# Attention kernel on one core: second layernorm's normalisation moved from ScalarE to VectorE, table casts moved up within the step

**Profile.** One profiled execution on the slowest core, in us unless ns is written; L12 is line 12 of the kernel. 1 busy time (PEld: TensorE's weight loads), 2 busy tenths in 40 slices (PEclk: granted clock), 3 DMA queues, 4 the chain that ended last, 5 costly groups with the idle time before them and its releaser, 6 DMA issues.

```text
span 468.1 us, 18953 instructions
## 1 busy us (share of the span) xinstructions
PE 384.5 (82%) x8234; PEld 305.4 (65%) x8234; DVE 298.9 (64%) x912; ACT 266.2 (57%) x498; POOL 159.5 (34%) x241
## 2 busy tenths in 40 slices
PE   1998778669998777798777788878997499999996
PEld 0865555559997777655666677766765356777754
DVE  2588456435777767763554454753897888888853
ACT  2498654455668777496334242436877475766541
POOL 6138642540014444131001110413357055544444
PEclk9999888598999999999899898988999789999999
DMA  7941110100002233003000000001300000000001
GB/s 211 240 124 25 25 25 22 24 2 3 5 17 73 70 104 95 27 1 92 3 3 6 3 6 3 6 3 55 103 2 2 2 0 25 22 24 25 23 25 45
DMA packets 22611, 18.35 MB, mean 39 GB/s; under 512 B 2080, under 2 KB 18848, under 8 KB 22528
## 3 DMA queue, kind: packets, MB, share of 16 engines
q1 hardware_dynamic: 22528, 17.14, 13.4%
HBM read 13.47 MB, written 2.10 MB: 33 GB/s over the span
## 4 chain that ended last, share of the span: by engine, by line
PE 66%; DVE 14%; issue 9%; ACT 8%; DMA 2%; SPq 1%; DVEq 0%; ACTq 0%
PE banks L1349 6%; PE banks L1459 5%; PE banks L1515 5%; PE banks L1534 5%; PE banks L1367 4%; PE banks L1481 4%; PE banks L1429 4%; PE banks L1380 4%; PE banks L1170 3%; PE banks L1160 3%; PE banks L1264 3%; ACT region_a L547 3%; PE banks L1331 3%; PE banks L1332 3%; DVE region_a L1009 3%
## 5 line engine op out<-in xcount | busy, mean ns | idle before, releaser
L537 ACT ACTIVATE region_a<-banks 128x1024 f32<-128x1024 f32 (+2 forms) x49 | 38.2, 802 | 29.4 <-PE banks L1429 19.2
L511 POOL TENSOR_TENSOR region_a<-region_h 128x512 f32<-128x512 f32 x32 | 39.7, 1272 | 40.9 <-DVE region_h L1118 40.8
L537 ACT ACTIVATE region_h<-banks 128x512 f32<-128x512 f32 (+2 forms) x40 | 30.4, 776 | 33.5 <-PE banks L1160 16.6
L491 POOL COPY region_r<-region_x 32x256 f32<-32x256 f32 x64 | 25.2, 394 | 67.0 <-PE banks L1349 64.1
L520 POOL TENSOR_TENSOR x_res<-x_res,w_att 128x128 f32<-128x128 f32 x32 | 13.9, 456 | 91.7 <-DVE w_att L1030 91.7
L1022 DVE COPY region_t<-banks 64x1024 f32<-64x1024 f32 x16 | 19.6, 1228 | 39.6 <-PE banks L1481 38.3
L537 ACT ACTIVATE region_t<-banks 64x1024 f32<-64x1024 f32 x16 | 16.3, 1017 | 42.6 <-PE banks L1481 39.6
L1367 PE MATMUL banks<-region_r,region_a 64*64 64x64 f32 x1024 | 29.0, 225 | 11.9 <-issue 11.9
L1429 PE MATMUL banks<-shared,region_r 128*64 128x128 bf16 x1024 | 33.7, 220 | 6.0 <-issue 3.2
L1349 PE MATMUL banks<-region_h,region_r 64*64 64x64 f32 x1024 | 37.2, 217 | 0.5 <-issue 0.5
L1349 PEld LDWEIGHTS banks<-region_h,region_r 64*64 64x64 f32 x1024 | 34.3, 133 | 2.2 <-issue 2.2
(11 more groups left out here) (211 smaller groups left out, 948.1 us busy)
## 6 DMA issues: line engine op xcount, KB each, us to landing
x_res<-in_x SPq DMA_DIRECT2D x8, 256.0 KB, 8.3
region_h<-in_ctx SPq DMA_DIRECT2D x8, 256.0 KB, 3.9
region_a<-in_w_down_router SPq DMA_DIRECT2D x16, 128.0 KB, 3.1
region_t<-in_ctx SPq DMA_DIRECT2D x8, 256.0 KB, 3.4
out_x<-x_res SPq DMA_DIRECT2D x8, 256.0 KB, 2.3
region_t<-region_h SPq DMA_DIRECT2D x12, 128.0 KB, 2.4
region_t<-in_a_down SPq DMA_DIRECT2D x8, 128.0 KB, 3.0
region_t<-in_b_down SPq DMA_DIRECT2D x8, 128.0 KB, 2.9
```

The lines of the kernel that those rows point to most:

```text
L491: pool.tensor_copy(dst, src).then_inc(xbd_pool, 1)
L511: pool.tensor_tensor(h_s(k)[:, part], h1_s[:, part], h2_s[:, part], ALU.add).then_inc(ff["h"], 1)
L537: return act.activation(dst, src, ACT.Copy)
```

**Starting point.**

| what | value |
|---|---|
| median of 3 runs | 465.53 us (462.8 to 466.4) |
| profiled execution, its own time | 469.93 us |
| profiled execution, span | 468.1 us |
| TensorE (PE) busy over the span | 384.5 us, 82% |
| VectorE (DVE) busy | 298.9 us, 64% |
| ScalarE (ACT) busy | 266.2 us, 57% |
| GpSimd (POOL) busy | 159.5 us, 34% |
| 20 to 40 us: busy PE / DVE / ACT, granted clock | 18.64 / 15.70 / 16.60 us, 1.00 |
| 40 to 60 us: the same | 14.21 / 11.67 / 13.89 us, 0.91 |
| 60 to 80 us: the same | 15.97 / 11.61 / 9.46 us, 0.83 |
| 80 to 100 us: the same | 15.62 / 7.90 / 8.20 us, 0.66 |

**Reference program.**

```python
x = x + tanh(g_xattn[0]) * L0_xattn(layernorm(x), ctx, ctx)   # causal, one head of 128
x = x + tanh(g_ffn[0])   * L0_ffn(layernorm(x))               # kmoe up, gelu, kmoe down, top 2 of 64
x = x + tanh(g_xattn[1]) * L1_xattn(layernorm(x), ctx, ctx)
x = x + tanh(g_ffn[1])   * L1_ffn(layernorm(x))               # 4 experts as low-rank changes

def layernorm(x, eps=1e-05):
    m, v = mean(x), var(x)
    return (x - m) / sqrt(v + eps)

def kmoe(x_flat, W_router, A, B, ...):      # A_up, B_up are the "up tables"
    vals, idx = top_k(x_flat @ W_router.T, 2)
    Y = einsum('nkoi,nij,nkpj->nkop', A[idx], xs, B[idx])
```

**Patch.** The second layernorm's normalisation of chunk j - 4 leaves ScalarE's step and becomes four `tensor_scalar` instructions of VectorE, placed after the statistics and ahead of the copy of the values. VectorE's transposes of the same rows follow it directly, in step j for chunk j - 4 and no longer at the head of step j + 1. ScalarE's casts of the up tables move from the end of the step to behind the exponential, ahead of the copy of the projection (L583).

```diff
@@ ScalarE, attention_step @@
                     act.activation(prob_s(L, k), sm_s(L, k), ACT.Exp, scale=SCALE).then_inc(S["prob"], 1)
+                for n in UP_CASTS.get(j, ()) if L == 0 else ():
+                    if n == 0:
+                        act.wait_ge(up_raw_in, 64)
+                    split_cast(act, n)
                 k = j - 1
...
                     normalise(ln_s(L, k), k, True, S["stats"], S["ln"])
-                k = j - 4
-                if L == 0 and here(k):
-                    if k >= 2:
-                        act.wait_ge(m_lnT_pe, k - 1)
-                        act.wait_ge(m_xt, k - 1)
-                    normalise(mln_s(k), k, False, m_stats, m_ln)
...
-                for n in UP_CASTS.get(j, ()) if L == 0 else ():
-                    if n == 0:
-                        act.wait_ge(up_raw_in, 64)
-                    split_cast(act, n)
@@ VectorE, attention_step @@
-                k = j - 5
-                if L == 0 and here(k):
-                    dve.wait_ge(m_ln, k + 1)
-                    for i in range(CHUNK):
-                        t = k * CHUNK + i
-                        ins = dve.transpose(
-                            xT[:, t * 128:(t + 1) * 128].rearrange("p (n b r) -> p b n r", n=4, b=4),
-                            mln_s(k)[:, i * 128:(i + 1) * 128])
-                    ins.then_inc(m_xt, 1)
                 k = j - 2
...
+                k = j - 4
+                if L == 0 and here(k):
+                    dve.wait_ge(m_stats, k + 1)
+                    if k >= 2:
+                        dve.wait_ge(m_lnT_pe, k - 1)
+                        dve.wait_ge(m_xt, k - 1)
+                    for i in range(CHUNK):
+                        at, c = k * W + i * D, CHUNK * (4 + k % 2) + i
+                        ins = dve.tensor_scalar(mln_s(k)[:, i * D:(i + 1) * D], x_res[:, at:at + D], rstd[:, c:c + 1],
+                                                shift[:, c:c + 1], ALU.mult, ALU.add)
+                    ins.then_inc(m_ln, 1)
+                    dve.wait_ge(m_ln, k + 1)
+                    for i in range(CHUNK):
+                        t = k * CHUNK + i
+                        ins = dve.transpose(
+                            xT[:, t * 128:(t + 1) * 128].rearrange("p (n b r) -> p b n r", n=4, b=4),
+                            mln_s(k)[:, i * 128:(i + 1) * 128])
+                    ins.then_inc(m_xt, 1)
                 k = j - 1
```

**Predicted.** ScalarE's in-order program was taken to bound steps 4 to 9 of the first attention. 10.8 us taken off, 1.5 us given back: net 9 us off 465.5, about 456.5; predicted 457 us, range 452 to 462.

**After the run.** The kernel now needs 2.7% less time.

The change makes the kernel faster: 453.02 us median of 5 runs (451.18 to 455.78) where the kernel before has 465.53. The ratio is 0.9731, 95% interval 0.9692 to 0.9771, so 12.5 us or 2.7% less. The profiled execution of the kernel after took 455.78 us, with a span of 454.0 us; that of the kernel before was a long one for its kernel (469.93 us), so differences of spans are not used, only stretches and medians.

A forecast was written before the change was run, and what follows sets the result against it.

The forecast's parts named there:

- main mechanism: First attention, steps 4 to 9: taking normalisation and casts off ScalarE's chain ahead of probabilities times values gains 10.8 us.
- The prices: On ScalarE's chain at step end: a second normalisation of four tiles costs about 1.5 us, a cast 0.95 us.
- The cast is free in the idle time of 3.5 us: ScalarE's cast moves into its 3.5 us wait for the projection and costs nothing there.
- I give back 1.5 us in steps 4 and 5: Steps 4 and 5: VectorE also has statistics of two further chunks, so 1.5 us of the gain is lost.
- the prediction's case against itself: All eight steps: VectorE delays value copy and scores' maximum 1.2 us each, 475 us; slower by over 1% had 0.04.
- a few microseconds more: TensorE: if shorter gaps keep it at the higher clock level, a few microseconds more come off; not in the sum.

**Why the prediction was right, and where its sum was off.**

The forecast was 457 us (452 to 462), faster by over 1% with a chance of 0.80. The kernel takes 453.0 us: direction and main mechanism right, gain 12.5 us where 8.5 were forecast. Below, a step is one round of the pipeline of the first attention, counted from one of TensorE's products of probabilities and values to the next, and the stretch is all of it from the product of step 3 to the router's result (72.4 us before, 59.3 after).

**Main cause.** ScalarE's in-order work at the end of each step of the first attention stood on the chain ahead of TensorE's product of probabilities and values, and the change takes it off. Making one half of the change at a time shows it: with only the normalisation moved to VectorE the kernel is 10.2 us faster, with only the casts moved 6.7 us, with both 12.5 us. At an unchanged clock of 1.00 each half has its own step: step 3 has a cast and loses 0.50 us with the casts alone and nothing with the normalisation alone; step 4 has a normalisation and loses 1.1 us with the normalisation alone and nothing with the casts alone. There ScalarE had eight normalising instructions in a row (3.17 us) and TensorE's product behind them waited 1.02 us; now it has four (1.64 us) and the product does not wait. VectorE's transposes, which also moved, do not stand ahead of this product. The end of step 4, first before, then after:

```profile
37.02 3.17 ACT L547 ACTIVATE region_a<-x_res,shift,rstd 128x128 f32<-128x128 f32 x8
...
40.52 0.67 PE L1249 MATMUL banks<-region_a 64*64 64x128 f32 x16 [1.02 <-ACT region_a L537]
```

```profile
36.97 1.64 ACT L547 ACTIVATE region_a<-x_res,shift,rstd 128x128 f32<-128x128 f32 x4
...
39.38 0.67 PE L1252 MATMUL banks<-region_a 64*64 64x128 f32 x16
```

**The prices.** The prediction took 0.95 us for a cast and 1.5 us for a second normalisation. The row that it names for the normalisation holds 1.27 us of it; 3.17 less 1.64 us is 1.53, so the price was right. What it took from them for steps 3 and 4 (0.5 and 1.3 us, less what VectorE gives back) was close: 0.50 and 1.09 us.

**"The cast is free in the idle time of 3.5 us"**, in which ScalarE waited for TensorE's projection, held in steps 6, 8 and 9, where no cast is on the chain any more. It failed in step 5: there the exponential waits for VectorE until 43.6 us, the cast comes behind it, and 0.65 us of it are on the chain.

**"I give back 1.5 us in steps 4 and 5"**, for VectorE's added work, was the right place and too little. The prediction had these two steps gain 3.4 less 1.5, so 1.9 us; they gained 0.55. VectorE has the statistics of two further chunks here and had no idle time ahead of the scores of step 5 before the change either, so the 1.1 us of normalisation move the maximum of the scores back by the same 1.1 us (from 11.7 to 12.9 us behind the product of step 3), while TensorE arrives earlier than it did. The copy of the values has the transposes, 0.9 us, ahead of it as well. TensorE waited 1.75 us for the values and ScalarE 3.5 us for the scores, and VectorE was busy for 8.5 of the 8.8 us of step 5. This is the mechanism of the prediction's case against itself (VectorE's longer step delays the values and the scores in all eight steps, 475 us), true in one step of the eight. Putting the copy of the values ahead of the normalisation took the one wait away and gained nothing, since VectorE's sum stays.

**The term left out of the sum is TensorE's clock.** The prediction named "a few microseconds more" and put none in. In steps 6 to 9 it had 6.9 us; 11.1 were measured. The difference is in the lengths of the same matmuls, at 1.2 GHz before and 2.4 GHz after: in step 6 the projection L1264 2.08 against 1.12 and the values' product L1271 1.31 against 1.09 us, in step 7 the projection 1.66 against 1.12 and the product of probabilities and values 0.77 against 0.67, in step 8 2.08 against 1.12 and 1.55 against 1.09 for the first two, in step 9 the transposes 1.11 against 0.66 and 0.63 against 0.38. That makes 3.9 us, and 6.9 and 3.9 are 10.8 of the 11.1. It fits step by step: without the clock's share, steps 6 to 9 gained 2.2, 1.0, 1.9 and 2.2 us, where the prediction had 2.0, 0.9, 2.0 and 2.0. The product of step 6 and the projection behind it, first before, then after:

```profile
48.82 0.67 PE L1249 MATMUL banks<-region_a 64*64 64x128 f32 x16 [2.10 <-ACT region_a L537]
...
51.42 2.08 PE L1264 MATMUL banks<-region_a,w_att 128*128 128x512 f32 x2
```

```profile
48.22 0.67 PE L1252 MATMUL banks<-region_a 64*64 64x128 f32 x16
...
50.82 1.12 PE L1267 MATMUL banks<-region_a,w_att 128*128 128x512 f32 x2
```

The low clock was no accident of one execution: a second profile of the unchanged kernel had the same four clocks. And TensorE's waits made it: with dummy matmuls in these waits and nothing else changed, all four steps had a clock of 1.00. The Trainium skill, on its page "TensorE: Matmul & The Clock Gate", section "HAM oscillation — how this bites in real kernels", describes a kernel whose waits, of 3 to 5 us, throttle TensorE again and again. This trace shows the same with shorter waits: none ahead of the low stretches of steps 6 to 8 was over 2.1 us. The one wait ahead of a step does not decide alone: with only the casts moved step 6 was low behind 1.15 us, and step 8 was at 1.00 behind 1.40.

What the clock is worth for the whole time is less sure. The dummy matmuls made the stretch 4.4 us shorter, but the kernel no faster (ratio 1.0017, 0.998 to 1.0053). So the 3.9 us are shown for the stretch; that they reach the end when the clock comes back by shorter waits is argued from the sum (13.1 us in the stretch, 12.5 in the medians), and why those of the dummies did not is open. The clock also explains why the halves make more than the whole. In the profiles they make 16.6 us of the stretch, and both together 13.1. Of the 3.5 us too many 2.0 are in step 8, where each half alone already brought the clock back to 1.00, so that its 1.4 us are counted twice; 1.2 are in step 5, where each half gained a little (0.5 and 0.2 us) and both together lost 0.5 to VectorE.

**The sum of the whole.** The prediction's terms made 9.3 us for the stretch, where 13.1 were measured. Missing were 3.9 us of clock, 0.9 us for all behind step 9, for which it had no term, and 0.3 us in steps 6 to 9; 1.35 us were too much for steps 4 and 5. That the time lies inside the range is owed in part to the last of these, which works against the others.

**A cost that the prediction did not see:** the last normalisation took 3.3 us in place of 1.1, since GpSimd's additions ran beside it; with these held back it took 1.1. It cost TensorE only 0.34 us of waiting, as the router was running meanwhile.

**What to carry to other kernels.**

Where an in-order engine is on the chain only at the end of a pipelined step, it is the order of its calls that counts: a call that falls into a wait in the middle of the step is free, the same call ahead of the copy that TensorE waits for costs up to its full time (here 0.5 to 0.95 us of a cast's 0.95 were on the chain, and 1.0 us or more of a normalisation's 1.5, outside the step that VectorE bounds). When work goes to an idle engine, check the fullest step and not the mean one: in the usual step VectorE's work of 6.5 us now just fits beside TensorE's 6.4, and the step that follows the two further sets of statistics lost 0.5 us, where 2.1 less VectorE's part were forecast as a gain. And if the steps to be shortened show a granted clock below 1.00, put the matmuls' lengths at both levels into the sum, with the whole-kernel effect as the uncertain part.

**What the runs showed of the hardware.**

- VectorE's `tensor_scalar` from SBUF to SBUF (128x128 fp32, two scalars per partition) takes 0.34 us, and four take 1.11. While GpSimd runs a large `tensor_tensor` on SBUF, one of them took up to 1.45 us in the changed kernel and up to 1.87 us with the copy of the values put first, and the four took 3.31 us (beside two additions of 1.3 us) or 3.74 (beside an operation of 2.13 us and an addition of 1.27). GpSimd's instructions kept their 1.27 and 2.13 us. With the additions held back, all 32 took at most 0.36 us. A GpSimd `tensor_tensor` on a tile of only 128x4 (1.04 us) ran beside the same four seven times without lengthening them (1.11 to 1.12 us) or itself. VectorE's operations that read PSUM (1.13 us for the four updates of x) met the large additions without being slowed.
- The Trainium skill, on its page "SBUF — State Buffer", sections "SBUF: two separate sides" and "Who interferes with whom", says that VectorE and GpSimd share one pair of SBUF ports under an exclusive lock, which whoever starts first holds for the whole instruction, and that a VectorE operation needs it in a two-port mode, or, against a GpSimd operation that reads SBUF, with two SBUF inputs. The runs with the large operations agree, if the `tensor_scalar` runs in a two-port mode, which no run here shows; the small operation does not fit a lock for the whole instruction, since it overlapped the normalisation and neither grew longer.
- The same instructions in the same order can meet another clock: step 5 of the first attention took 8.84 us at 1.00 in one execution and 9.96 us at 0.74 in another, behind nearly the same waits of TensorE (1.75 and 1.08 us in the one, 1.78 and 0.87 in the other).
